# Opening LayerNorm and in_proj two chunks at a time, and the quantised weight prepared and first used at the last in_proj

## The chip, the cores and the metric

The kernel runs on all eight cores of one Trainium2 chip. Each core does the same work on its own four sequences; nothing passes between cores. The metric is the time of an execution on the device, in microseconds, that of the slowest core; the median of three executions is taken.

## What is computed

32 sequences of 512 token ids go through an embedding, a state-space block and a linear layer with quantised operands, each behind a LayerNorm and with a residual. Cut to what matters:

```python
h = table[x] * keep_mask[x]                           # 256 wide
n = layernorm(h)
u, res = split(n @ in_proj_w.T, 512)                  # 512 + 256
u = causal_depthwise_conv4(u) + conv_b
delta = softplus(u @ dt_proj_w.T + dt_proj_b)
g = u * sigmoid(delta)
y = scan(state * 0.9 + g * 0.1)                       # along the tokens
h = h + y @ out_proj_w.T + res
n2 = layernorm(h)
xq, xs = mx_quantize(n2)                              # blocks of 32, nearest point of the FP6 grid
wq, ws = mx_quantize(ffn_w)                           # 256 x 256, the same rule
h = h + (xq * xs) @ (wq * ws).T + ffn_b
```

## The kernel before, in words

A core takes its sequences (s = 0 to 3) one behind the other, each as four chunks of 128 tokens (c = 0 to 3). GpSimd gathers table rows, ScalarE multiplies them by the mask (`mask_rows`), the first LayerNorm makes `n1`, and TensorE turns it to channels. Every large product runs as three passes of split numbers: an operand is rounded to a high part (`..._hi`, by ScalarE) and the rest is kept as a low part (`..._lo`, by VectorE or GpSimd); hi x hi, lo x hi and hi x lo are summed in PSUM.

- in_proj gives u in four blocks m of 128 channels, one PSUM bank each. The first tap of the convolution is ScalarE's (`first_tap(s, m)`), the three others are VectorE's (`convolve`), which writes u to SBUF. `u_bank_free` holds in_proj(3,2) and in_proj(3,3) back until the convolutions of (3,0) and (3,1) have read their banks (`u_ready`).
- `split_u` makes `u_hi` on ScalarE and `u_lo` on GpSimd; dt_proj follows on TensorE, tanh on ScalarE, the product with u on VectorE (`gate`), `split_g` makes `g_hi` and `g_lo`. out_proj's results are scanned by VectorE (`scan`), and `merge` sums the scan with the residual part of in_proj (TensorE); `add_h` adds h.
- The second LayerNorm's result is quantised on VectorE: `block_max`, `block_scale`, `inverse_scale`, `round_to_grid`, `dequantise`. It is turned on TensorE and split (`xT_hi`, `xT_lo`), `linear(s)` multiplies it with the weight, GpSimd adds the bias to h ahead of that (`add_bias`), VectorE adds the linear result (`add_linear`), and it is stored.

The weight of the linear layer is rounded to its FP6 grid on the chip, once: `weight_neighbours` (8 VectorE operations: scale, two candidates by way of 8-bit floats), `compare_weight` (3), `choose_weight` (3), each counted by `ffn_step`. TensorE turns the result (`transpose_weight`), ScalarE moves it out of PSUM (`linear_hi`: `ffn_hi` and `ffn_T`), GpSimd makes `ffn_lo` (`linear_lo`).

Every engine has a list of calls at the end of its block, written by hand. It runs them in this order, and each call waits on semaphores for what it needs. So an instruction that waits holds everything behind it on its engine.

In the opening, sequence 0 goes in two parts: chunks 0 to 2, and chunk 3 (`first_part`). VectorE computes the LayerNorm's moments (`nm`, minus the mean; `ve`, variance plus epsilon), GpSimd the inverse root (a power) and `nmr`, their product. Statistics of sequence 1 are taken on VectorE between the convolutions of sequence 0.

Of the kernel before, what the change touches and what calls it, by code (L numbers as in the profile page):

```python
# [49 lines left out]
WARM_UP = 9  # L50


def lm_tower_kernel(nc, x, table, in_wT, small, dt_wT, out_wT, ffn_w, ffn_b, out):
# [14 lines left out]
    with ExitStack() as ctx:  # L68
# [1448 lines left out]
```

## Time and profile before

| | us |
|---|---|
| runs of the kernel | 156.28, 154.77, 155.36 |
| median | 155.36 |
| the profiled execution | 156.21 |
| its span, slowest core (core 4) | 154.4 |
| spans of the eight cores | 151.3 to 154.4 |
| TensorE busy in that span | 137.3 (89%) |
| VectorE busy | 119.2 (77%) |
| ScalarE busy | 83.1 (54%) |
| GpSimd busy | 92.0 (60%) |

The profiled execution's time is 1.8 us longer than its span, which goes from the first instruction to the last. A share of busy time is a mean over stages with different limits; what counts is which engine is waited for in a stage, and that is read from the timelines. PE is TensorE, PEld its weight loads, DVE VectorE, ACT ScalarE, POOL GpSimd, SP the queue that issues most transfers.

### The profile page before, as it was taken

The page shows a single profiled execution, that of the slowest core. Times are in us where ns is not written, and L with a number is a line of the kernel's source. Part 1 is how long each engine was busy: PE and PEld are TensorE (multiplying, and loading weights), DVE is VectorE, ACT ScalarE, POOL GpSimd, SP SyncE. Part 2 cuts the span into 40 slices and gives each one's busy share as a digit, 9 for nine tenths or more (in the row PEclk, how much of TensorE's full clock was granted, in tenths as well). Part 3 has the DMA queues.
Part 4 walks back from the last instruction along what each step waited for, and adds up shares of the span by engine and source line. Part 5 has one row for each costly group of instructions (what it writes and reads, how often), then busy time and mean ns, then how long its engine had stood idle before and what let it go on. Part 6 is the DMA issues. An engine that isn't in the chain of part 4 may idle for free.

```text
span 154.4 us, 2180 instructions; the slowest of 8 cores (151.3 to 154.4 us)
## 1 busy us (share of the span) xinstructions
PE 137.3 (89%) x772; PEld 118.3 (77%) x772; DVE 119.2 (77%) x204; ACT 83.1 (54%) x160; POOL 92.0 (60%) x102
## 2 busy tenths in 40 slices
PE   0075999499999999999999999999999989999892
PEld 0074978378878889878779688988999989999571
DVE  0049689997799998999999944799999355997932
ACT  3073686194999765459872349553432396005530
POOL 5769969597799870839993613639436175040260
PEclk9999599978999999999999999999999999999999
DMA  4879931001300011000000000000300000030016
GB/s 41 239 155 214 285 87 39 2 0 47 94 0 4 0 38 34 0 0 0 0 0 4 0 0 0 0 0 4 136 0 0 0 4 2 0 140 0 2 57 215
DMA packets 5019, 7.12 MB, mean 46 GB/s; under 512 B 784, under 2 KB 3728, under 8 KB 5008
## 3 DMA queue, kind: packets, MB, share of 16 engines
q1 hardware_dynamic: 4240, 4.87, 11.3%
q0 software_dynamic: 768, 2.11, 5.7%
q8 instruction: 6, 0.10, 0.3%
q14 instruction: 5, 0.04, 0.1%
HBM read 4.88 MB, written 2.10 MB: 45 GB/s over the span
## 4 chain that ended last, share of the span: by engine, by line
PE 65%; DVE 20%; ACT 5%; DMA 4%; issue 2%; POOL 2%; SPq 0%; DVEq 0%; ACTq 0%; POOLq 0%
DVE u L838 8%; DMA g<-in_wT 4%; PE psZ L1212 3%; PE psT L1212 3%; PE psZ L1206 3%; PE psT L1207 3%; PE psT L1206 3%; PE psT L1278 2%; PE psT L1277 2%; PE psT L1281 2%; PE psZ L1207 2%; PE psZ L1381 2%; PE psU L1191 2%; PE psU L1184 2%; PE psU L1185 2%
## 5 line engine op out<-in xcount | busy, mean ns | idle before, releaser
L838 DVE SCALAR_TENSOR_TENSOR u<-psU,smalls,u 128x511 f32<-128x511 f32 (+2 forms) x36 | 25.8, 744 | 2.8 <-ACT u L558 2.3
L365 POOL TENSOR_TENSOR u_lo<-u,u_hi 128x512 fp32r<-128x512 f32 x16 | 21.5, 1356 | 9.8 <-ACT u_hi L565 9.5
L371 POOL TENSOR_TENSOR g_lo<-g,g_hi 128x512 fp32r<-128x512 f32 x12 | 16.7, 1403 | 13.5 <-ACT g_hi L576 13.5
L322 POOL DMA_INDIRECT rows<-table,ids x16 | 17.0, 1063 | 5.0 <-issue 3.7
L565 ACT ACTIVATE u_hi<-u 128x512 fp32r<-128x512 f32 x16 | 10.0, 629 | 15.8 <-DVE u L838 15.5
L558 ACT ACTIVATE u<-psU,smalls 128x512 f32<-128x512 f32 x12 | 9.2, 777 | 7.7 <-PE psU L1191 6.6
L1206 PE MATMUL psZ<-u_hi,dt_hi 128*128 128x512 f32 x24 | 9.8, 407 | 2.2 <-ACT u_hi L565 2.2
L1392 PE MATMUL psZ<-ident 128*128 128x128 f32 x18 | 3.9, 409 | 8.7 <-DMA rows<-table,ids 8.7
L800 DVE BATCH_NORM_STATS2 stats<-rows 128x6 f32<-128x256 f32 x8 | 3.1, 418 | 9.9 <-ACT rows L516 9.9
L1392 PEld LDWEIGHTS psZ<-ident 128*128 128x128 f32 x18 | 3.8, 320 | 8.6 <-issue 8.6
L1206 PE MATMUL psT<-u_hi,dt_hi 128*128 128x512 f32 x24 | 9.9, 412 | 0.0
L1207 PE MATMUL psT<-u_hi,dt_lo 128*128 128x512 f32 x24 | 9.8, 407 | 0.0
L1277 PE MATMUL psT<-g_hi,ow_hi 128*128 128x512 f32 x24 | 9.6, 400 | 0.0
L1297 PE MATMUL psO<-in_hi,nT_hi 128*128 128x256 f32 x32 | 9.5, 298 | 0.0
L1278 PE MATMUL psT<-g_hi,ow_lo 128*128 128x512 f32 x24 | 9.5, 396 | 0.0
L1281 PE MATMUL psT<-g_lo,ow_hi 128*128 128x512 f32 x24 | 9.5, 396 | 0.0
L1207 PE MATMUL psZ<-u_hi,dt_lo 128*128 128x512 f32 x24 | 9.5, 396 | 0.0
L395 POOL TENSOR_TENSOR rstd<-ve,neg_half 128x2 f32<-128x2 f32 x2 | 2.3, 1150 | 11.4 <-DVE ve L908 11.4
L1299 PE MATMUL psO<-in_hi,nT_lo 128*128 128x256 f32 x32 | 9.0, 281 | 0.0
L1298 PE MATMUL psO<-in_lo,nT_hi 128*128 128x256 f32 x32 | 9.0, 281 | 0.0
L1212 PE MATMUL psT<-u_lo,dt_hi 128*128 128x512 f32 x24 | 8.9, 415 | 0.0
L1184 PE MATMUL psU<-nT_hi,in_hi 128*128 128x512 f32 x22 | 8.9, 403 | 0.0
(197 smaller groups left out, 455.0 us busy)
## 6 DMA issues: line engine op xcount, KB each, us to landing
dt_stage<-dt_wT SPq DMA_DIRECT2D x4, 256.0 KB, 4.5
out<-h SPq DMA_DIRECT2D x2, 512.0 KB, 2.9
g<-in_wT SPq DMA_DIRECT2D x1, 768.0 KB, 6.4
ow_stage<-out_wT SPq DMA_DIRECT2D x1, 512.0 KB, 6.3
out<-h SPq DMA_DIRECT2D x2, 256.0 KB, 2.2
rows<-table,ids POOLq DMA_INDIRECT x16, 3.4
h<-ffn_w SPq DMA_DIRECT2D x1, 256.0 KB, 7.7
out<-dt_stage SPq DMA_DIRECT2D x1, 256.0 KB, 2.6
```

Source lines behind the costliest of these rows:

```text
L322: pool.indirect_dma_start(out=rows[:, s, c, :], out_offset=None, in_=table, in_offset=at).then_inc(done, 16)
L365: pool.tensor_tensor(u_lo[:, m, :], u[:, m, :], f32(u_hi[:, m, :]), ALU.subtract).then_inc(u_lo_ready[m], 1)
L371: pool.tensor_tensor(g_lo[:, m, :], g[:, m, :], f32(g_hi[:, m, :]), ALU.subtract).then_inc(g_lo_ready[m], 1)
L565: act.activation(u_hi[:, m, :], u[:, m, :], ACT.Copy).then_inc(u_hi_ready[m], 1)
L838: dve.scalar_tensor_tensor(u[:, m, back:T], u_psum_tile(s, m)[:, 0:T - back], conv_w[:, m, TAPS - 1 - back:TAPS - back], u[:, m, back:T], ...
L1184: pe.matmul(u_psum_tile(s, m), in_hi[:, k, o], nT_hi[:, s % 2, k, :], start=(k == 0), stop=False)
L1206: pe.matmul(z_psum_tile(m), dt_hi[:, k, o], u_hi[:, k, :], start=(k == 0), stop=False)
L1207: pe.matmul(z_psum_tile(m), dt_lo[:, k, o], u_hi[:, k, :], start=False, stop=False)
L1212: ins = pe.matmul(z_psum_tile(m), dt_hi[:, k, m * P:(m + 1) * P], u_lo[:, k, :], start=False, stop=(k == M - 1))
L1277: pe.matmul(psT[:, d, :], ow_hi[:, k, o], g_hi[:, k, :], start=(k == 0), stop=False)
L1278: pe.matmul(psT[:, d, :], ow_lo[:, k, o], g_hi[:, k, :], start=False, stop=False)
L1281: ins = pe.matmul(psT[:, d, :], ow_hi[:, k, o], g_lo[:, k, :], start=False, stop=(k == M - 1))
```

## The change

Opening. `first_part` is now chunks 0 and 1, then 2 and 3. In each part VectorE normalises the first chunk and ScalarE the second. The in_proj weight comes in two transfers (k = 0, 1) and is split k by k, both low parts by VectorE, none by GpSimd. The small parameters come by ScalarE's queue. TensorE starts its warm-up passes (8, before 9) behind the first gathered chunk, runs two more between the parts (`keep_clock`), and interleaves in_proj of all four m with the two parts, where before all of m = 0 came first. GpSimd issues all four gathers of sequence 1 behind `first_n1` = 2 (before, two came straight behind those of sequence 0 and two behind `in_lo`), and takes the moments of sequence 1 (`moments1`) from VectorE. The loads of the out_proj weight, the bias and the linear weight wait for later events.

```diff
         def first_part(part):
-            return slice(0, C - 1) if part == 0 else slice(C - 1, C)
+            return half_span(part)
...
+            sp.wait_ge(gathered[1][1], 16 * C // 2)
             sp.dma_start(ow_stage[:], out_wT.rearrange("(k p) o -> p k o", p=P)).then_inc(ow_loaded, 16)
             sp.dma_start(bias[:], ffn_b.partition_broadcast(P)).then_inc(bias_loaded, 16)
+            sp.wait_ge(dt_lo_ready, M)
             sp.dma_start(fw, ffn_w.rearrange("(t p) k -> p t k", p=P)).then_inc(ffn_loaded, 16)
...
+            def moments1():
+                pool.wait_ge(aggr1_done, 1)
+                pool.tensor_tensor(ve1[:], mv1[:, :, 1], eps[:], ALU.add).then_inc(var1_ready, 1)
+                pool.tensor_tensor(nm1[:], mv1[:, :, 0], minus_1[:], ALU.mult).then_inc(nm1_ready, 1)
...
             gather(0, range(C))
-            gather(1, range(0, 2))
             pool.wait_ge(const_ready, 7)
             first_inverse_root(0)
             first_inverse_root(1)
-            pool.wait_ge(in_hi_ready, 1)
-            pool.tensor_tensor(in_lo[:, 1, :], in_stage[:, 1, :], f32(in_hi[:, 1, :]),
-                               ALU.subtract).then_inc(in_lo_ready[1], 1)
-            gather(1, range(2, C))
+            pool.wait_ge(first_n1, 2)
+            gather(1, range(0, C))
             dt_proj_lo(0)
             dt_proj_lo(1)
             gather(2, range(0, 1))
-            pool.wait_ge(bias_loaded, 16)

             split_u(0, 0)
             gather(2, range(1, 2))
             split_u(0, 1)
             dt_proj_lo(2)
+            moments1()
             inverse_root1(1)
...
+            def first_normalise(part):
+                c = first_part(part).stop - 1
+                act.wait_ge(first_nmr, part + 1)
+                normalise_chunk(0, c, n1[:, c, :], h[:, 0, c, :]).then_inc(first_n1_by_act if part == 0 else n1_ready, 1)
...
+            keep_clock(psZ[:, 0, 0:P], WARM_UP)
+            first_to_channels(0)
+            keep_clock(psZ[:, 0, 0:P], 2)
+            first_in_proj_hi(0, 0)
+            first_in_proj_hi(0, 1)
+            first_to_channels(1)
+            first_in_proj_hi(0, 2)
+            first_in_proj_hi(0, 3)
+            for m in range(M):
+                first_in_proj_lo(0, m)
+                first_in_proj_hi(1, m)
+                first_in_proj_lo(1, m)
```

VectorE at the end of the opening, before: the moments (L810, L811), the third and fourth convolution (L838; one convolution is three rows, of 511, 510 and 509 columns), then the weight.

```order
L807 BN_AGGR mv<-stats 128x2 x4
L810 TENSOR_SCALAR nm<-mv 128x4
L811 TENSOR_SCALAR ve<-mv 128x4
L838 SCALAR_TENSOR_TENSOR u<-psO,smalls,u 128x511
L838 SCALAR_TENSOR_TENSOR u<-psO,smalls,u 128x510
L838 SCALAR_TENSOR_TENSOR u<-psO,smalls,u 128x509
L838 SCALAR_TENSOR_TENSOR u<-psO,smalls,u 128x511
L838 SCALAR_TENSOR_TENSOR u<-psO,smalls,u 128x510
L838 SCALAR_TENSOR_TENSOR u<-psO,smalls,u 128x509
L756 TENSOR_REDUCE amax<-h 128x16
L759 TENSOR_SCALAR bscale<-amax 128x16
L762 RECIPROCAL brecip<-bscale 128x16
```

The same place in the changed kernel; L815 and L822 are the statistics of sequence 1, L843 is `nT_lo` of sequence 1, L863 the gates.

```order
L854 SCALAR_TENSOR_TENSOR u<-psU,smalls,u 128x509
L815 BN_STATS stats<-rows 128x6 x2
L854 SCALAR_TENSOR_TENSOR u<-psO,smalls,u 128x511
L854 SCALAR_TENSOR_TENSOR u<-psO,smalls,u 128x510
L854 SCALAR_TENSOR_TENSOR u<-psO,smalls,u 128x509
L815 BN_STATS stats<-rows 128x6 x2
L822 BN_AGGR mv<-stats 128x2 x4
L854 SCALAR_TENSOR_TENSOR u<-psO,smalls,u 128x511
L854 SCALAR_TENSOR_TENSOR u<-psO,smalls,u 128x510
L854 SCALAR_TENSOR_TENSOR u<-psO,smalls,u 128x509
L843 TENSOR_TENSOR nT_lo<-psU,nT_hi 128x1024
L863 SCALAR_TENSOR_TENSOR g<-psZ,u 128x512 x2
```

The moments are gone from VectorE, and the eight steps of the weight no longer stand between the fourth convolution and `nT_lo`.

The weight. `weight_neighbours` now stands behind `split_nT(3)` on VectorE, `compare_weight` between `gate(2,1)` and `gate(2,2)`, `choose_weight` behind `gate(2,3)`. `transpose_weight` follows out_proj(2) on TensorE, and `linear(0)` follows in_proj(3,3), where it stood ahead of in_proj(3,0). `linear_hi` and `linear_lo` now follow `split_u(3,1)` on ScalarE and GpSimd; GpSimd's `add_bias(1)` stays ahead of that. Two calls of last_dt_proj move ahead of `merge(2)`, and `add_linear(0)` moves between convolve(3,2) and convolve(3,3). The steps' tiles move to other places (the weight itself to the upper half of `dt_stage`), h2 of sequence 2 lies in `ow_stage`, and `add_h(2)` has no wait for the first store any more.

```diff
-            weight_neighbours()
...
-            compare_weight()
...
-            choose_weight()
...
             split_nT(3)
+            weight_neighbours()
             split_xT(0)
             gate(2, 0)
             gate(2, 1)
+            compare_weight()
             gate(2, 2)
             block_max(1)
             gate(2, 3)
+            choose_weight()
+            dve.wait_ge(ffn_step, 14)
             block_scale(1)
             inverse_scale(1)
             round_to_grid(1)

             convolve(3, 0, 0, 1, 0, 1, 1)
             dequantise(1)
-            add_linear(0)
             scan(2, 0)
             scan(2, 1)
-            convolve(3, 2, 2, 3, 2, 3, 3)
+            convolve(3, 2, 2, 2)
+            add_linear(0)
+            convolve(3, 3, 3, 3)
...
-            linear(0)

             in_proj_hi(3, 0)
             in_proj_hi(3, 1)
             in_proj_lo(3, 0)
             in_proj_lo(3, 1)
             out_proj(2)
+            transpose_weight()
             in_proj(3, 2)
             in_proj(3, 3)
+            linear(0)
             last_dt_proj(0, 0, (0, 1))
             last_dt_proj(1, 0, (0, 1))
+            last_dt_proj(0, 1, (0, 1))
+            last_dt_proj(1, 1, (0, 1))
             merge(2, 0)
             merge(2, 1)
             transpose_all_xd(1)
-            last_dt_proj(0, 1, (0, 1))
-            last_dt_proj(1, 1, (0, 1))
```

VectorE between `nT_lo` of sequence 3 (L827) and the first convolution of sequence 3 (L838), before:

```order
L827 TENSOR_TENSOR nT_lo<-psU,nT_hi 128x1024
L946 TENSOR_TENSOR xT_lo<-psU,xT_hi 128x1024
L847 SCALAR_TENSOR_TENSOR g<-psZ,u 128x512 x2
L847 SCALAR_TENSOR_TENSOR g<-psT,u 128x512
L913 TENSOR_REDUCE amax<-n 128x32
L847 SCALAR_TENSOR_TENSOR g<-psT,u 128x512
L919 TENSOR_SCALAR bscale<-amax 128x32
L925 RECIPROCAL brecip<-bscale 128x32
L932 SCALAR_TENSOR_TENSOR q<-n,brecip 128x1024
L838 SCALAR_TENSOR_TENSOR u<-psU,smalls,u 128x511
```

The same place in the changed kernel, from compare on (L793 to L796; `xT`, `linear_copy` and `dt_stage` are homes of the weight's steps); the eight rows of `weight_neighbours`, `xT_lo` and two gates stand ahead of it.

```order
L793 TENSOR_TENSOR linear_copy<-xT,dt_stage 128x512
L794 TENSOR_TENSOR xT<-xT,dt_stage 128x512
L796 SCALAR_TENSOR_TENSOR linear_copy<-xT,linear_copy 128x512
L863 SCALAR_TENSOR_TENSOR g<-psT,u 128x512
L927 TENSOR_REDUCE amax<-n 128x32
L863 SCALAR_TENSOR_TENSOR g<-psT,u 128x512
L801 TENSOR_TENSOR xT<-xT,linear_copy 128x512
L803 TENSOR_TENSOR dt_stage<-dt_stage,xT 128x512
L805 SCALAR_TENSOR_TENSOR dt_stage<-dt_stage,bscale 128x512
L933 TENSOR_SCALAR bscale<-amax 128x32
L939 RECIPROCAL brecip<-bscale 128x32
L946 SCALAR_TENSOR_TENSOR q<-n,brecip 128x1024
```

Ahead of the convolution stand the six operations shown, and eight more ahead of these rows.

TensorE from the last in_proj (L1185, L1191) on, before; L1243 to L1245 are last_dt_proj:

```order
L1185 MATMUL psU<-nT_hi,in_lo 128x512
L1184 MATMUL psU<-nT_hi,in_hi 128x512
L1185 MATMUL psU<-nT_hi,in_lo 128x512
L1191 MATMUL psU<-nT_lo,in_hi 128x512 x2
L1243 MATMUL psZ<-u_hi,dt_hi 128x256
L1244 MATMUL psZ<-u_hi,dt_lo 128x256
L1245 MATMUL psZ<-u_lo,dt_hi 128x256
```

And now, with the first passes of `linear(0)` (L1374 to L1376):

```order
L1208 MATMUL psU<-nT_hi,in_lo 128x512
L1207 MATMUL psU<-nT_hi,in_hi 128x512
L1208 MATMUL psU<-nT_hi,in_lo 128x512
L1214 MATMUL psU<-nT_lo,in_hi 128x512 x2
L1374 MATMUL psO<-ffn_hi,xT_hi 128x256
L1375 MATMUL psO<-ffn_lo,xT_hi 128x256
L1376 MATMUL psO<-ffn_hi,xT_lo 128x256
```

The linear layer of sequence 0 stands where last_dt_proj began, and holds it back until the weight's halves are there.

## Rows read from the trace of the kernel before

**Rows 1.** Cores: span and mean granted TensorE clock.

```profile
core 0: 151.4 us, clock 1.000
...
core 4: 154.4 us, clock 0.978
```

**Rows 2.** Core 4 by stage: length, PE, PEld, DVE, ACT, POOL busy, clock, DMA, GB/s.

```profile
13.00:18.70 5.70, 4.34 (x20) 3.71 (x21) 4.92 (x8) 3.35 (x7) 5.20 (x5) 0.73 0.90 241
...
67.70:97.70 30.00, 29.56 (x163) 24.98 (x162) 24.32 (x37) 20.51 (x40) 17.26 (x19) 1.00 0.00 1
```

**Rows 3.** The page's costliest groups: busy time, mean ns of one; idle before.

```profile
L365 POOL TENSOR_TENSOR u_lo<-u,u_hi 128x512 fp32r<-128x512 f32 x16 | 21.5, 1356 | 9.8 <-ACT u_hi L565 9.5
...
L322 POOL DMA_INDIRECT rows<-table,ids x16 | 17.0, 1063 | 5.0 <-issue 3.7
```

**Rows 4.** Timeline, core 4, opening: start, duration, instruction, [idle before].

```profile
12.67 0.66 POOL L328 TENSOR_TENSOR rstd<-ve,neg_half 128x1 f32<-128x1 f32 x1
...
25.65 2.41 DVE L810 TENSOR_SCALAR nm<-mv 128x4 f32<-128x4 f32 x1
...
28.04 4.53 DVE L838 SCALAR_TENSOR_TENSOR u<-psO,smalls,u 128x511 f32<-128x511 f32 x6
...
39.30 0.39 PE L1184 MATMUL psU<-nT_hi,in_hi 128*128 128x512 f32 x1
```

**Rows 5.** Timeline, core 0, end of the opening.

```profile
23.96 0.38 DVE L810 TENSOR_SCALAR nm<-mv 128x4 f32<-128x4 f32 x1
...
24.32 4.53 DVE L838 SCALAR_TENSOR_TENSOR u<-psO,smalls,u 128x511 f32<-128x511 f32 x6
...
29.05 0.20 POOL L358 TENSOR_TENSOR nmr<-nm,rstd 128x4 f32<-128x4 f32 x1
...
32.75 1.00 ACT L551 ACTIVATE nT_hi<-psU 128x1024 fp32r<-128x1024 f32 x1
...
34.79 1.20 DVE L827 TENSOR_TENSOR nT_lo<-psU,nT_hi 128x1024 fp32r<-128x1024 f32 x1
...
36.14 0.47 PE L1184 MATMUL psU<-nT_hi,in_hi 128*128 128x512 f32 x1 [0.71 <-DVE nT_lo L827]
```

**Rows 6.** Timeline of VectorE, core 4, up to the fourth sequence's first convolutions.

```profile
87.56 1.19 DVE L827 TENSOR_TENSOR nT_lo<-psU,nT_hi 128x1024 fp32r<-128x1024 f32 x1
...
91.06 1.22 DVE L946 TENSOR_TENSOR xT_lo<-psU,xT_hi 128x1024 fp32r<-128x1024 f32 x1 [2.31 <-ACT xT_hi L602]
...
96.91 1.22 DVE L913 TENSOR_REDUCE amax<-n 128x32 f32<-128x1024 f32 x1 [1.30 <-ACT n L596]
...
99.09 0.96 DVE L919 TENSOR_SCALAR bscale<-amax 128x32 f32<-128x32 f32 x1
...
101.64 4.29 DVE L838 SCALAR_TENSOR_TENSOR u<-psU,smalls,u 128x511 f32<-128x511 f32 x6
```

**Rows 7.** Timeline of VectorE, core 4, steps of the weight where they stood.

```profile
32.49 0.68 DVE L756 TENSOR_REDUCE amax<-h 128x16 f32<-128x512 f32 x1
...
36.48 0.41 DVE L773 CAST h<-q 128x512 f32<-128x512 fp8e4 x1
...
55.30 0.68 DVE L779 TENSOR_TENSOR xT<-xd,h 128x512 f32<-128x512 f32 x1
...
63.90 1.81 DVE L788 TENSOR_TENSOR h<-h,xT 128x512 f32<-128x512 f32 x1
```

**Rows 8.** Timeline of GpSimd, core 4.

```profile
63.88 2.99 POOL L371 TENSOR_TENSOR g_lo<-g,g_hi 128x512 fp32r<-128x512 f32 x2
...
104.12 2.41 POOL L402 TENSOR_TENSOR h<-h,bias 128x1024 f32<-128x1024 f32 x1
```

**Rows 9.** Timeline, core 4, weight's move out of PSUM, linear, last in_proj.

```profile
74.34 0.58 ACT L505 ACTIVATE ffn_hi<-psO 128x512 fp32r<-128x512 f32 x1
...
95.43 0.28 PE L1351 MATMUL psO<-ffn_hi,xT_hi 128*128 128x256 f32 x1
...
106.72 0.40 PE L1184 MATMUL psU<-nT_hi,in_hi 128*128 128x512 f32 x1
```

More of the change, by code:

```diff
@@ L272, in _ @@
             sp.dma_start(ids[:], x).then_inc(ids_loaded, 16)
-            sp.dma_start(in_stage, in_wT.rearrange("(k p) o -> p k o", p=P)).then_inc(in_loaded, 16)
-            sp.dma_start(smalls[:], small).then_inc(small_loaded, 16)
+            for k in range(KD):
+                sp.dma_start(in_stage[:, k, :], in_wT[k * P:(k + 1) * P]).then_inc(in_loaded[k], 16)
             for half in range(2):
@@ L475, in _ @@
             split_u(3, 1)
+            linear_lo()
             split_u(3, 2)
@@ L704, in _ @@
             split_u(3, 1)
+            linear_hi()
             first_tap(3, 2)
@@ L816, in normalise_first, with first_split_nT @@
                                   ALU.mult).then_inc(first_n1, 1)
-            def first_split_nT():
-                for part in range(2):
-                    t = first_tokens(part)
-                    dve.wait_ge(first_nT_hi, part + 1)
-                    dve.tensor_tensor(nT_lo[:, 0, :, t], first_psum(part)[:, :, t], f32(nT_hi[:, 0, :, t]),
-                                      ALU.subtract).then_inc(first_nT_lo, 1)
+            def first_split_nT(part):
+                t = first_tokens(part)
+                dve.wait_ge(first_nT_hi, part + 1)
+                dve.tensor_tensor(nT_lo[:, 0, :, t], first_psum(part)[:, :, t], f32(nT_hi[:, 0, :, t]),
+                                  ALU.subtract).then_inc(first_nT_lo, 1)
             def split_nT(s):
@@ L872, in add_h @@
                 dve.wait_ge(merged[half], s + 1)
-                if half == 0 and s == 2:
-                    dve.wait_ge(stored[0], 16)
                 cs = half_span(half)
@@ L1080, in _, with keep_clock, first_to_channels @@
         def _(pe):
[L1082 to L1093 removed]
+            def keep_clock(to, count):
+                for _ in range(count):
+                    pe.matmul(to, ident[:], ident[:], start=True, stop=True)
+            def first_to_channels(part):
+                for c in range(C)[first_part(part)]:
+                    if c % 2 == 0:
+                        pe.wait_ge(first_n1, part + 1)
+                    elif part == 0:
+                        pe.wait_ge(first_n1_by_act, 1)
+                    else:
+                        pe.wait_ge(n1_ready, 1)
+                    for k in range(KD):
+                        ins = pe.transpose(first_psum(part)[:, k, c * P:(c + 1) * P], n1[:, c, k * P:(k + 1) * P],
+                                           ident[:])
+                ins.then_inc(first_turned, 1)
             def psU_convolved(s):
@@ L1389, in _ @@
             pe.wait_ge(ident_ready, 1)
-            pe.wait_ge(first_gathered[1], 16)
-            for _ in range(WARM_UP):
-                pe.matmul(psZ[:, 0, 0:P], ident[:], ident[:], start=True, stop=True)
-            first_to_channels()
-            first_in_proj()
-            for m in range(1, M):
-                in_proj(0, m)
+            pe.wait_ge(first_gathered[0], 16)
+            keep_clock(psZ[:, 0, 0:P], WARM_UP)
[10 more added lines that the diff above has]
+                first_in_proj_lo(1, m)
             pe.wait_ge(first_nT_lo, 2)
```

164 lines of the change are left out of this document (81 added, 83 removed).

## The prediction

> **What bounds the kernel now.** I read the cores first. The slowest, core 4, spans 154.4 us, core 0 spans 151.4 us [rows 1]. In_proj of the second sequence starts on TensorE at 39.30 us on core 4 [rows 4] and at 36.14 us on core 0 [rows 5]. From there to the end it is 115.1 us on core 4 (154.4 - 39.30) and 115.3 us on core 0 (151.4 - 36.14). So the 3 us between them lie ahead of that point, and everything behind it takes the same time on both.
>
> The stages of core 4 come next [rows 2]. Between 67.70 and 97.70 us TensorE is busy for 29.56 of 30.00 us at full granted clock: there the time is TensorE's instruction stream itself, and whatever makes that stream wait is paid in full at the end. In the opening the picture is another one: TensorE is busy 4.34 of 5.70 us, the granted clock averages 0.73 (a mix of the two levels, 2.4 and 1.2 GHz), GpSimd is busy 5.20 of 5.70.
>
> The third view is the timeline of VectorE ahead of the last in_proj [rows 6]. It finishes `nT_lo` of sequence 3 at 87.56 + 1.19 = 88.75 us after a stretch with next to no idle time, then has holes (2.31 us ahead of `xT_lo`, 1.30 us ahead of the block maximum), and starts convolve(3,0) and (3,1) at 101.64 us. Those are what in_proj(3,2) and (3,3) need: `u_bank_free` makes them wait for `u_ready[0]` and `u_ready[1]`. The pair takes 4.29 us and ends at 105.93; TensorE, held by its own stream, comes to in_proj(3,2) at 106.72 [rows 9]. The convolutions are just 0.8 us ahead of the need for them. That is all the slack the late half of this change has to live on.
>
> **The opening.** On core 4 VectorE's four-number `nm` took 2.41 us [rows 4]; the same instruction took 0.38 us on core 0 [rows 5]. Convolve(0,2) and (0,3) follow at 28.04 instead of 24.32, 3.7 us later: 2.0 of it is this wait behind GpSimd's multiplications, the other 1.7 had come in before it, in the stage with the low clock. The change hands `nm` and `ve` of sequence 1 to GpSimd, so this wait can't happen on VectorE. It also takes eight weight steps from between convolve(0,3) and `nT_lo`: on core 0 `nT_hi` is done at 32.75 + 1.00 = 33.75 and `nT_lo` starts only at 34.79, so 1.04 us come free there.
>
> What takes over is GpSimd. All four gathers of sequence 1 now stand behind `first_n1` = 2, which I put at 13.9 us (the last inverse root ends at 12.67 + 0.66 = 13.33 [rows 4], and a normalisation is behind it). Then come six gathers in all (1.06 us each plus about 0.2 of issue, 7.5 us [rows 3]), three `dt_lo` and two `u_lo` (1.3 us each at their least, 6.5 us; the mean of `u_lo` is 1.36 [rows 3]), and moments, inverse root and `nmr`, about 1.8: 13.9 + 15.8 = 29.7. On core 0 before it was 29.05 + 0.20 = 29.25. So I take 36.14 - 1.04 + 0.3 = 35.4 us for in_proj(1), the same on every core, and **-3.9 us** for the slowest. In_lo, which GpSimd loses, goes to VectorE in a place where it waits for statistics; at nothing, and about 1 us if that cover is gone. If the clock still falls on one die the 1.7 us stay, and it is -2.2. No row shows the new interleaved first in_proj, so the gain stands between -2.2 and -3.9; I take the far end because core 0 shows the opening without either disturbance.
>
> **The weight's steps on VectorE.** The twelve large operations and two small ones leave places at 32 to 37 us, 54 to 56 and 63 to 67 us [rows 7] and now stand between 88.75 and convolve(3,0). The neighbours took 32.49 to 36.89, 4.4 us, and some 0.8 of that is a wait inside it; I take 3.5. Compare is three operations of 0.68 each, 2.0 us, choose likewise 2.0 if nothing contends. What they leave behind gains little: convolve(2,0), the first of the long busy stretch, waits for ScalarE's first tap and that for TensorE, and not for the weight.
>
> From 88.75: neighbours 3.5, `xT_lo` 1.2, two gates 1.3, compare 2.0, gate 0.7, block maximum 1.2, gate 0.7, choose 2.0, scale 0.45, reciprocal 0.35, rounding 1.2, together 14.6, so convolve(3,0) would start at **103.35** with all the old holes filled.
>
> That isn't all, since VectorE and GpSimd wait for each other. The second operation of choose took 1.81 us where its like takes 0.68 [rows 7], just as GpSimd's two `g_lo` ran 63.88 to 66.87, at 1.5 each [rows 8]. The tiny block scale took 0.96 us beside another `g_lo` [rows 6]. Instructions that read PSUM (the convolutions, gates, scans) don't show it. In the new place compare meets the first `g_lo` (1.3 us), the middle of choose the fourth (about 0.9 left), and the scale or the rounding meets `add_bias`, 2.41 us [rows 8], which GpSimd starts right behind the fourth `g_lo` at about 103.5. That is 4.6 us in turns, and convolve(3,0) starts at **107.95** instead of 101.64.
>
> The Trainium skill, "GPSIMD Engine Reference", section "8. Key points", says that GpSimd shares its SBUF interfaces with VectorE, with contention for VectorE instructions in a 2-port performance mode or with two SBUF inputs. By that rule the two-input operations of choose and the rounding would still meet `g_lo` and `add_bias`, some 3.3 of the 4.6 us, and the one-input scale would not: 160.6 us. The scale at 0.96 us speaks against the exception.
>
> **TensorE behind it.** `linear(0)`, 24 passes from 95.43 to 98.30, no longer stands ahead of in_proj(3,0); so out_proj(2) is over by about 104.5 instead of 106.72. The transposes of the weight follow, about 0.5 us, and hide. Then TensorE waits for `u_ready[0]`: 107.95 + 2.85 = 110.8, an idle stretch of about 5.8 us; the second comes at 112.25. Then `linear(0)` wants the weight's halves. ScalarE: `u_hi` 0.63, then the two moves of `linear_hi`, 1.06 [rows 9], done at 113.95. GpSimd: `u_lo` of (3,1) from 112.9, 1.36, and some 0.7 behind VectorE's dequantise, 114.95; `linear_lo` of the same shape, 1.3: 116.25. The linear layer takes 2.87 us: over at **119.1**. Before, all of this was over when in_proj(3,3) ended: 106.72 + 2.8 = 109.5. That is **+9.6 us** on a stream that has no idle time to give it back from: the two last_dt_proj calls that moved ahead of merge(2) only change places behind the wait, and add_linear(0) between the last convolutions waits for the late linear layer, too.
>
> What I cost at nothing: the later load of the weight (wanted at 88, with no transfer under way near it), the bias and out_proj weights (wanted after 38), the dropped wait for the first store, the other homes of the tiles. GpSimd's `linear_lo` leaves a place where GpSimd was not waited for.
>
> **The sum.** The profiled execution took 156.21 us for a span of 154.4, 1.8 around it. It is 0.85 us above the median of 155.36, and within the runs shown. 154.4 - 3.9 + 9.6 + 1.8 = **161.9 us**.
>
> **The rivals.**
>
> *B, the turns cost nothing there.* GpSimd's work could fall beside VectorE's PSUM-reading instructions, the gates and the convolutions. Then convolve(3,0) starts at 103.35, `u_ready[1]` is at 107.65, `u_hi` 108.3, `u_lo` 109.65, `linear_lo` 110.95, the linear layer over at 113.8, +4.3: 156.2 - 3.9 + 4.3 = 156.6. For it speaks that compare's operations ran at 0.68 in the old place; against it that four `g_lo` and `add_bias` are 7.6 us of GpSimd in a window of 15.
>
> *C, the other side: the weight hides.* VectorE carried 9.5 us of weight work ahead of 68 us and is rid of it. If this brings its long busy stretch forward by 3 us and more, the steps sit in the holes, convolve(3,0) starts by about 100.2, and TensorE finds both the convolutions and `linear_lo` ready (by 107.8). That point decides. Then only the opening is left, with 0.35 us more at the transposes: 152.6. Against it is that the busy stretch starts on a tap that TensorE releases.
>
> *D, A with the clock.* The stage with the low clock cost 0.27 of 5.70 us, 1.5 us, after TensorE had stood in short stretches. Two idle stretches of TensorE near 107 and 115 could each bring that: +3.0, 164.9. The row speaks for it only in the opening, where TensorE had done little before.
> The Trainium skill, "TensorE: Matmul & The Clock Gate", section "HAM oscillation — how this bites in real kernels", says that gaps in matmul work put the clock back to half. By that rule D would be the likelier one; the late stages of before have no gap to show it.
>
> **How the numbers follow.** A 0.50, B 0.20, C 0.16, D 0.14. I forecast A's 161.9. One per cent, 1.55 us, is about what a measurement of this kernel can tell from no change. C is faster (0.16). B lies within 1% of 155.36 for the most part (0.14) and a little above it for the rest (0.06); A and D are slower, so slower has 0.70. The range goes from below B, 155.5, to D, 165.0, and takes in A with the opening's smaller gain, 163.6; it leaves out C and little else.
>
> **What would show it.** In the changed kernel's timeline: in_proj(1,0) at about 35.4 us on all cores (opening); from there everything shifted alike up to `nT_lo` of sequence 3, near 85; convolve(3,0) 19 us behind the end of that `nT_lo` where before it was 12.9 (14.6 would be B); choose's operations and the scale well over 0.68 and 0.45; TensorE idle for 5 us and more ahead of in_proj(3,2), released by VectorE, and again ahead of the linear layer, released by GpSimd's `ffn_lo`. The forecast is wrong if VectorE gets to `nT_lo` of sequence 3 some 3 us earlier than the opening alone explains, or if TensorE doesn't idle there.

## The result, and the profile after

| | before | changed |
|---|---|---|
| median, us | 155.06 | 163.07 |
| lowest to highest of 4 | 154.10 to 156.28 | 162.37 to 164.19 |
| profiled execution, us | 156.21 | 162.95 |
| its slowest core, us | 154.4 (core 4) | 161.1 (core 1) |

The changed kernel is slower: 1.0507 times the kernel before, with a 95% interval of 1.045 to 1.0564. The forecast was 161.9 us, slower, by the chain called A. Some executions of a kernel fall in a slower state, with one die at a lower clock; the ratios here leave these out, and of the medians in the table below only those of `linear_fill` and `old_opening_hole` hold any (0.2 us at most).

The cores of the changed kernel (span, mean granted clock), against [rows 1]. The eight spans go from 159.7 to 161.1 us, 1.4 us apart, where they were 3.1 us apart; core 1 is the slowest now:

```profile
core 0: 159.8 us, clock 0.979
...
core 1: 161.1 us, clock 0.978
```

VectorE of the changed kernel on core 1, from `nT_lo` of sequence 3 to the first convolution, against [rows 6]. L794 belongs to compare, L805 is the last of choose, L933 the block scale:

```profile
85.47 1.19 DVE L843 TENSOR_TENSOR nT_lo<-psU,nT_hi 128x1024 fp32r<-128x1024 f32 x1
...
89.86 1.22 DVE L960 TENSOR_TENSOR xT_lo<-psU,xT_hi 128x1024 fp32r<-128x1024 f32 x1
...
92.79 1.78 DVE L794 TENSOR_TENSOR xT<-xT,dt_stage 128x512 f32<-128x512 f32 x1
...
99.34 1.67 DVE L805 SCALAR_TENSOR_TENSOR dt_stage<-dt_stage,bscale 128x512 f32<-128x512 f32 x1
...
101.05 2.24 DVE L933 TENSOR_SCALAR bscale<-amax 128x32 f32<-128x32 f32 x1
...
104.86 4.28 DVE L854 SCALAR_TENSOR_TENSOR u<-psU,smalls,u 128x511 f32<-128x511 f32 x6
```

`nT_lo` ends at 86.66 us and the convolution begins 18.20 us later; it was 12.89 us before (88.75 to 101.64). The neighbours fill the time between the first two rows, compare and choose the other holes of [rows 6], and three operations are far over their price: 1.78 and 1.67 us for what takes 0.68, and 2.24 for a scale of 32 numbers a partition.

GpSimd of the same core stands beside just these:

```profile
92.42 1.60 POOL L380 TENSOR_TENSOR g_lo<-g,g_hi 128x512 fp32r<-128x512 f32 x1 [5.01 <-ACT g_hi L587]
...
98.95 1.51 POOL L380 TENSOR_TENSOR g_lo<-g,g_hi 128x512 fp32r<-128x512 f32 x1 [0.91 <-ACT g_hi L587]
...
100.42 2.82 POOL L412 TENSOR_TENSOR h<-h,bias 128x1024 f32<-128x1024 f32 x1
...
109.88 2.06 POOL L374 TENSOR_TENSOR u_lo<-u,u_hi 128x512 fp32r<-128x512 f32 x1 [0.16 <-ACT u_hi L576]
...
111.90 1.27 POOL L344 TENSOR_TENSOR ffn_lo<-ffn_T,ffn_hi 128x512 fp32r<-128x512 f32 x1
```

The scale runs from 101.05 to 103.29 and `add_bias` (L412) from 100.42 to 103.24: they end together. L794, begun at 92.79, has a `g_lo` up to 94.02 beside it, and L805, begun at 99.34, one up to 100.46. `u_lo` at 109.88 takes 2.06 us where the one ahead of it took 1.28; VectorE's dequantise runs beside it, from 109.05 to 110.80. `linear_lo` (L344), behind it, is over at 113.17.

TensorE: in_proj(1,0), in_proj(3,2) (L1207), the first pass of `linear(0)` (L1374), the first of last_dt_proj (L1266):

```profile
37.17 0.39 PE L1207 MATMUL psU<-nT_hi,in_hi 128*128 128x512 f32 x1
...
107.75 0.79 PE L1207 MATMUL psU<-nT_hi,in_hi 128*128 128x512 f32 x1 [5.21 <-DVE u L854]
...
113.42 0.36 PE L1374 MATMUL psO<-ffn_hi,xT_hi 128*128 128x256 f32 x1 [0.19 <-POOL ffn_lo L344]
...
116.37 0.28 PE L1266 MATMUL psZ<-u_hi,dt_hi 128*128 128x256 f32 x1
```

TensorE stands 5.21 us for VectorE's convolution, and begins `linear(0)` when GpSimd has `ffn_lo`. For that it stands only 0.19 us (0.2 to 1.3 us on the other cores), since in_proj(3,3), at a fallen clock, ends at 113.23. Last_dt_proj in the kernel before, on core 4:

```profile
109.53 0.28 PE L1243 MATMUL psZ<-u_hi,dt_hi 128*128 128x256 f32 x1
```

Last_dt_proj starts 79.20 us behind in_proj(1,0); before it was 70.23 (39.30 to 109.53). That is **+8.97 us**. From last_dt_proj to the end it is 44.7 us (161.1 - 116.37), before 44.9 (154.4 - 109.53): nothing of it comes back. In front of in_proj(1,0) the slowest core gained 39.30 - 37.17 = **2.13 us**. 154.4 - 2.13 + 8.97 is 161.2, and the span is 161.1. The profiled execution of before was 1.15 us over its median, though. Between the medians there are 8.0 us, and that leaves about 1 us for the opening.

The stages of the same core, columns as in [rows 2]:

```profile
13.00:18.70 5.70, 5.15 (x28) 5.03 (x29) 3.05 (x9) 2.59 (x6) 3.53 (x5) 1.00 0.43 117
...
90.00:100.00 10.00, 10.00 (x43) 7.81 (x43) 9.81 (x12) 7.43 (x13) 5.21 (x4) 1.00 0.00 0
...
100.00:112.00 12.00, 6.79 (x24) 5.24 (x23) 11.83 (x13) 2.95 (x5) 6.65 (x5) 0.76 0.00 0
...
112.00:118.00 6.00, 5.81 (x41) 5.02 (x41) 4.54 (x6) 1.41 (x2) 2.45 (x2) 0.91 0.01 3
```

The opening's clock is full now (it was 0.73). Behind the idle stretch it falls: 0.76 on the mean of 100 to 112 us, 0.91 after that.

### The profile page after: what moved, and what is told of

The parts are those of the page before. It is cut to its first block, busy times and chain, and to the rows that moved or that the text cites. A ratio compares the mean times of both kernels' runs of the same rounds, so it can differ in the third digit from the quotient of the medians.

```text
span 161.1 us, 2224 instructions; the slowest of 8 cores (159.7 to 161.1 us)
## 1 busy us (share of the span) xinstructions
PE 139.9 (87%) x792; PEld 120.1 (75%) x792; DVE 116.7 (72%) x202; ACT 83.7 (52%) x162; POOL 89.4 (55%) x104
## 4 chain that ended last, share of the span: by engine, by line
PE 50%; DVE 22%; POOL 13%; issue 6%; DMA 5%; ACT 3%; DVEq 0%; ACTq 0%; POOLq 0%
DVE u L854 6%; POOL rows L326 5%; DMA rows<-table,ids 3%; POOL u_lo L374 2%; POOL dt_lo L338 2%; PE psU L1207 2%; PE psZ L1404 2%; PE psU L1214 2%; PE psU L1208 2%; PE psZ L1235 2%; DMA ids<-x 2%; PE psO L1404 2%; PE psO L1320 2%; PE psO L1321 2%; PE psO L1322 2%
## 5 line engine op out<-in xcount | busy, mean ns | idle before, releaser
L380 POOL TENSOR_TENSOR g_lo<-g,g_hi 128x512 fp32r<-128x512 f32 x12 | 15.9, 1342 | 10.4 <-ACT g_hi L587 10.4
L1207 PE MATMUL psU<-nT_hi,in_hi 128*128 128x512 f32 x20 | 9.0, 451 | 5.2 <-DVE u L854 5.2
L1104 PE MATMUL psZ<-ident 128*128 128x128 f32 x20 | 4.8, 428 | 8.1 <-DMA rows<-table,ids 8.1
L1104 PEld LDWEIGHTS psZ<-ident 128*128 128x128 f32 x20 | 4.5, 331 | 8.0 <-issue 8.0
L523 ACT ACTIVATE rows<-rows 128x256 f32<-128x256 f32 x16 | 7.8, 506 | 2.9 <-DMA rows<-table,ids 2.9
L1207 PEld LDWEIGHTS psU<-nT_hi,in_hi 128*128 128x128 f32 x20 | 4.3, 215 | 6.5 <-DVE u L854 5.4
L539 ACT ACTIVATE n<-rows,nmr,rstd 128x256 f32<-128x256 f32 x14 | 7.4, 591 | 3.3 <-POOL nmr L367 2.4
```

The costliest lines, as they stand in the source:

```text
L380: pool.tensor_tensor(g_lo[:, m, :], g[:, m, :], f32(g_hi[:, m, :]), ALU.subtract).then_inc(g_lo_ready[m], 1)
L1207: pe.matmul(u_psum_tile(s, m), in_hi[:, k, o], nT_hi[:, s % 2, k, :], start=(k == 0), stop=False)
```

## The experiments

All times are medians, and the ratio is to runs of the kernel before beside them on the same chip. Their median lay between 155.06 and 156.07 us, so kernels are compared by the ratio and not by the first column. "Last_dt behind in_proj" is the one number that I compare across kernels: the time from in_proj(1,0) to the first last_dt_proj on the slowest core of the profiled execution. What is left behind it is 44.6 to 45.0 us in all kernels but `fill_busy`, where it is 45.7 on the two slowest cores and 44.9 to 45.1 on the six others.

| kernel | us | ratio to before (95%) | in_proj(1,0) | last_dt behind in_proj |
|---|---|---|---|---|
| before | 155.06 | 1 | 39.30 | 70.23 |
| changed | 163.07 | 1.0507 (1.045 to 1.0564) | 37.17 | 79.20 |
| opening_only | 155.08 | 0.9949 (0.9915 to 0.9982) | 38.21 | 70.35 |
| weight_only | 164.70 | 1.0568 (1.0511 to 1.0625) | 38.62 | 79.16 |
| old_opening_hole | 156.34 | 1.0042 (0.9993 to 1.0091) | 39.45 | 70.48 |
| dve_back | 160.78 | 1.0290 (1.0227 to 1.0353) | 37.51 | 76.77 |
| dve_back_busy | 158.92 | 1.0237 (1.017 to 1.0303) | 37.28 | 75.28 |
| bias_later | 162.49 | 1.0426 (1.0362 to 1.0489) | 36.38 | 78.55 |
| linear_fill | 160.83 | 1.0326 (1.0249 to 1.0403) | 36.91 | 77.21 |
| fill_busy | 158.29 | 1.0162 (1.0096 to 1.0229) | 35.97 | 74.92 |
| fill_busy_bias | 157.75 | 1.0152 (1.0078 to 1.0225) | 36.95 | 73.94 |
| after_busy | 164.67 | 1.0585 (1.0514 to 1.0656) | 36.72 | 80.68 |
| both_early | 154.27 | 0.9936 (0.9897 to 0.9976) | 37.40 | 70.52 |
| both_early_gather | 153.47 | 0.9863 (0.9811 to 0.9915) | 35.72 | 70.56 |

**The two halves apart.** `opening_only` takes the weight's part of the change back, with its tiles; only `h2` of sequence 2 stays in `ow_stage`. The heart of its edit:

```diff
             convolve(0, 3, 3, 3)
+            weight_neighbours()
             split_nT(1)
...
-            weight_neighbours()
             split_xT(0)
...
             dequantise(1)
+            add_linear(0)
...
+            linear(0)
             in_proj_hi(3, 0)
```

> The opening of the change, with the weight's steps, its tiles and the linear layer where they stood before. Theory (the opening gains, the weight loses): in_proj(1,0) at 35.5 to 37.5 us on all cores but for the eight weight steps that stand ahead of it again, the rest as before, 152 to 154 us, ratio 0.98 to 0.99. Rival (the opening's gain is only that one core was disturbed in the profile of before): 155, ratio 1.00.

`weight_only` is the other half, the weight's part in the kernel before:

```diff
-            weight_neighbours()
             split_nT(1)
...
             split_nT(3)
+            weight_neighbours()
             split_xT(0)
```

> The kernel before with the weight's part of the change alone (steps, tiles, linear layer, h2 of sequence 2). Theory: +8.5 to +10 us, 164 to 165. Rival (opening and weight hurt each other): clearly under 161.

The weight's part costs 8.9 us alone (79.16 against 70.23) as in the whole change. The opening gave 0.5% where I had put 1 to 2%: the slowest core came to in_proj(1,0) at 38.21 us, and the others at 36.1 to 37.8, with the weight's steps ahead of `nT_lo` again.

**What the opening is worth.**

```diff
-            weight_neighbours()
             split_nT(1)
...
             scan(0, 1)
+            weight_neighbours()
             compare_weight()
```

> The kernel before with one call moved: weight_neighbours from ahead of nT_lo of sequence 1 to behind scan(0). Theory (of the opening's gain the part that counts is that the weight's steps leave nT_lo's way): in_proj(1,0) about 1 us earlier than before on the undisturbed cores, ratio 0.99 to 0.995. Rival (the new opening itself gains): ratio 1.00.

A miss. Seven cores come to in_proj(1,0) at 34.5 to 36.6 us, so the steps did leave the way. Core 4 has the wait of [rows 4] again, and it sets the time:

```profile
25.83 2.40 DVE L810 TENSOR_SCALAR nm<-mv 128x4 f32<-128x4 f32 x1
...
39.45 0.40 PE L1184 MATMUL psU<-nT_hi,in_hi 128*128 128x512 f32 x1
```

A gain on the undisturbed cores is worth nothing while one core comes some 4 us later, 2.0 us of it (2.40 against 0.38 in [rows 5]) in this wait. The seven are no later than the undisturbed cores of the changed kernel (35.5 to 35.9 us on six of them): on such cores the new opening itself adds nothing to what the steps' leaving gives. What it adds is that none of its cores comes at 39 us (the latest is at 38.21, in `opening_only`). In the changed kernel the slowest core waits for something else; core 0 and core 1 show it (the last chunk's mask, `nmr` of sequence 1 and in_proj(1,0) on core 0; then the mask and `nmr` on core 1):

```profile
10.90 0.51 ACT L523 ACTIVATE rows<-rows 128x256 f32<-128x256 f32 x1 [1.14 <-DMA rows<-table,ids]
...
29.45 0.20 POOL L367 TENSOR_TENSOR nmr<-nm,rstd 128x4 f32<-128x4 f32 x1
...
35.64 0.40 PE L1207 MATMUL psU<-nT_hi,in_hi 128*128 128x512 f32 x1
```

```profile
12.50 0.51 ACT L523 ACTIVATE rows<-rows 128x256 f32<-128x256 f32 x1 [1.46 <-DMA rows<-table,ids]
...
30.97 0.20 POOL L367 TENSOR_TENSOR nmr<-nm,rstd 128x4 f32<-128x4 f32 x1
```

On core 1 the last chunk arrives 1.6 us later than on core 0 (mask at 12.50 against 10.90), `nmr` comes 1.52 us later and in_proj(1,0) 1.53. From its first gather of sequence 1 (14.58 and 16.17 us) to `nmr` GpSimd has no gap over 0.3 us on either core, so its queue carries a late arrival to the end undiminished. The delay begins at the first gather of sequence 0: its token ids are there 1.3 us later (it starts at 3.99 against 2.70 us). Why, no run shows.

**VectorE's place or the linear layer's.** `dve_back` moves VectorE's steps alone.

```diff
             scan(0, 1)
+            weight_neighbours()
+            compare_weight()
             gate(1, 0)
...
             split_nT(2)
+            choose_weight()
             gate(1, 2)
...
+            dve.wait_ge(ffn_step, 14)
...
             split_nT(3)
-            weight_neighbours()
             split_xT(0)
...
-            choose_weight()
-            dve.wait_ge(ffn_step, 14)
             block_scale(1)
```

> The changed kernel with VectorE's weight steps taken back ahead of the long busy stretch (neighbours and compare behind scan(0), choose behind split_nT(2)); TensorE, ScalarE and GpSimd keep the change's order, so linear(0) still stands behind in_proj(3,3) and wants linear_lo. Theory (VectorE's queue ahead of convolve(3,0) holds TensorE): convolve(3,0) about 13 us behind the end of nT_lo of sequence 3 instead of 18.2, no wait of TensorE for it; what is left is the wait of linear(0) for ffn_lo, near 108 instead of 113.2; 157.9 us. Rival (the linear layer's late place is the loss): 161 and more. Rival (all of it VectorE): 153.

Nearer the rival: 160.78 is 2.9 us over the theory. The convolutions are 13.95 us behind `nT_lo`, as expected but for a turn with `add_bias` that now falls on the rounding (L946). The linear layer still waits for `ffn_lo`, and then the clock falls. VectorE, GpSimd and TensorE in order of time:

```profile
99.07 2.30 DVE L946 SCALAR_TENSOR_TENSOR q<-n,brecip 128x1024 fp8e4<-128x1024 f32 x1
...
100.24 3.37 POOL L412 TENSOR_TENSOR h<-h,bias 128x1024 f32<-128x1024 f32 x1
...
101.29 4.27 DVE L854 SCALAR_TENSOR_TENSOR u<-psU,smalls,u 128x511 f32<-128x511 f32 x6
...
108.33 1.26 POOL L344 TENSOR_TENSOR ffn_lo<-ffn_T,ffn_hi 128x512 fp32r<-128x512 f32 x1
...
109.85 0.35 PE L1374 MATMUL psO<-ffn_hi,xT_hi 128*128 128x256 f32 x1 [2.56 <-POOL ffn_lo L344]
...
114.28 0.28 PE L1266 MATMUL psZ<-u_hi,dt_hi 128*128 128x256 f32 x1
```

The stage, columns as in [rows 2]:

```profile
110.00:115.00 5.00, 5.00 (x31) 5.00 (x32) 2.07 (x4) 0.63 (x1) 1.27 (x1) 0.66 0.01 3
```

`linear(0)` starts 72.34 us behind in_proj(1,0), 3.9 us earlier than in the changed kernel (76.25), but runs into a clock of 0.66 and takes 4.43 us instead of 2.95.

`dve_back_busy` keeps TensorE going in both gaps:

```diff
             transpose_weight()
+            for m in range(M):
+                pe.wait_ge(gated[m], 3)
+            keep_clock(psZ[:, 0, 0:P], 4)
             in_proj(3, 2)
             in_proj(3, 3)
+            keep_clock(psZ[:, 0, 0:P], 9)
             linear(0)
```

> The kernel of dve_back with 4 and 9 passes of the identity on TensorE in its two idle stretches, ahead of in_proj(3,2) and of linear(0); they add work that nobody uses. Theory (TensorE stands, its granted clock falls, and that costs 1.4 us behind it): clock 1.00 from 105 to 120 us, 159.4 us or 1.4 less than dve_back. Rival (the lower clock lies under other waits, or comes all the same): as dve_back, 160.8, or longer by the passes.

TensorE's second run of passes, `linear(0)` and last_dt_proj:

```profile
106.87 2.17 PE L1104 MATMUL psZ<-ident 128*128 128x128 f32 x18
...
109.61 0.36 PE L1374 MATMUL psO<-ffn_hi,xT_hi 128*128 128x256 f32 x1 [0.57 <-POOL ffn_lo L344]
...
112.56 0.28 PE L1266 MATMUL psZ<-u_hi,dt_hi 128*128 128x256 f32 x1
```

The stage, columns as in [rows 2]:

```profile
110.00:115.00 5.00, 5.00 (x44) 5.00 (x43) 3.55 (x5) 0.63 (x1) 1.29 (x1) 1.00 0.00 0
```

The passes (L1104) fill the gap, the clock stays at 1.00, and last_dt_proj comes at 75.28 instead of 76.77: the clock cost 1.5 us. The late linear layer alone then costs 75.28 - 70.23 = 5.05 us. That includes 1.07 us of the turn with `add_bias` (the convolutions come 13.96 us behind `nT_lo`, before 12.89), since `linear_lo` stands behind split_u(3,1).

**The linear layer out of the way.** `linear_fill` leaves VectorE's steps where the change put them:

```diff
+            linear_hi()
             split_u(3, 0)
             split_u(3, 1)
-            linear_hi()
...
             transpose_weight()
+            linear(0)
             in_proj(3, 2)
             in_proj(3, 3)
-            linear(0)
```

(with `linear_lo` on GpSimd likewise).

> The changed kernel with linear_hi and linear_lo ahead of split_u(3,0), and linear(0) between transpose_weight and in_proj(3,2), where TensorE stood idle. VectorE's steps stay where the change put them. Theory (5 us of the loss are linear(0) waiting behind in_proj(3,3) for operands made behind split_u(3,1), 3.9 are VectorE's): the linear layer runs in TensorE's idle time, last_dt_proj begins at 110 to 111 us instead of 116.5, 157 to 158 us. Rival (VectorE's queue is all of the loss): 162 and more.

It gained, but 3 us less than expected. GpSimd's `linear_lo`, and `linear(0)` and last_dt_proj on TensorE:

```profile
103.57 2.25 POOL L344 TENSOR_TENSOR ffn_lo<-ffn_T,ffn_hi 128x512 fp32r<-128x512 f32 x1 [0.55 <-ACT ffn_T L513]
...
106.08 0.55 PE L1374 MATMUL psO<-ffn_hi,xT_hi 128*128 128x256 f32 x1 [3.78 <-POOL ffn_lo L344]
...
114.12 0.28 PE L1266 MATMUL psZ<-u_hi,dt_hi 128*128 128x256 f32 x1
```

The stage, columns as in [rows 2]:

```profile
105.00:110.00 5.00, 3.92 (x18) 3.95 (x19) 4.93 (x7) 1.26 (x2) 2.47 (x3) 0.50 0.01 3
```

TensorE had stood 3.78 us, and the linear layer behind that ran at 0.50. `fill_busy` puts 15 passes into that gap:

```diff
             transpose_weight()
+            for m in range(M):
+                pe.wait_ge(gated[m], 3)
+            keep_clock(psZ[:, 0, 0:P], 15)
             linear(0)
```

> The kernel of linear_fill with 15 such passes ahead of linear(0), where TensorE stood 3.8 us. Theory (the clock, 0.50 between 105 and 110 us, ate the gain of linear_fill, since the linear layer and in_proj then lay on the path): last_dt_proj begins near 111.8 instead of 114.0 us, 158.5 us. Rival: as linear_fill, 160.8.

The same of this kernel:

```profile
101.19 3.51 PE L1104 MATMUL psZ<-ident 128*128 128x128 f32 x30
...
105.14 0.36 PE L1374 MATMUL psO<-ffn_hi,xT_hi 128*128 128x256 f32 x1 [0.44 <-POOL ffn_lo L344]
...
110.89 0.28 PE L1266 MATMUL psZ<-u_hi,dt_hi 128*128 128x256 f32 x1
```

The stage, columns as in [rows 2]:

```profile
105.00:110.00 5.00, 4.86 (x33) 4.52 (x34) 4.96 (x7) 1.58 (x3) 2.61 (x2) 1.00 0.00 0
```

77.21 becomes 74.92: the clock had cost 2.3 us here, and 1.4 to 2.6 on the eight cores (76.35 to 77.52 in `linear_fill`, 74.9 to 75.0 on all of them now). With VectorE's steps late, and the linear layer out of the way as far as it goes, 74.92 - 70.23 = 4.69 us are left. Not all of that is the convolutions': they begin at 103.67, and in_proj(3,2) could follow 2.89 us later as in the changed kernel, at 106.56, but `linear(0)` with its late operands holds it until 108.08. With the 5.05 of the linear layer's place the sum is 9.7; together they cost 8.97.

**The turns with GpSimd.** `bias_later` moves one call:

```diff
-            add_bias(1)
             split_u(3, 0)
             split_u(3, 1)
             linear_lo()
             split_u(3, 2)
             split_u(3, 3)
+            add_bias(1)
```

> The changed kernel with GpSimd's add_bias(1) moved behind linear_lo and split_u(3,3). Theory (turns between VectorE and GpSimd): the block scale falls from 2.24 to about 0.3 us, convolve(3,0) and all behind it come about 2 us earlier, 161 us. Rival (the long scale has another cause, the operations cost what they cost): unchanged, 163.

VectorE's scale and first convolution:

```profile
100.28 0.18 DVE L933 TENSOR_SCALAR bscale<-amax 128x32 f32<-128x32 f32 x1
...
102.03 4.28 DVE L854 SCALAR_TENSOR_TENSOR u<-psU,smalls,u 128x511 f32<-128x511 f32 x6
```

The stage, columns as in [rows 2]:

```profile
110.00:115.00 5.00, 4.41 (x25) 4.44 (x26) 2.38 (x4) 0.63 (x1) 1.62 (x2) 0.66 0.00 0
```

The scale falls from 2.24 to 0.18 us and the convolutions come 16.14 us behind `nT_lo` instead of 18.20. That much is shown. Of the 2.06 us only 0.65 arrive at last_dt_proj (78.55): `linear(0)` now meets a clock of 0.66. That is so on cores 0, 1 and 5. On the five others the clock falls already under in_proj(3,2) and (3,3), to 0.50 to 0.71 between 105 and 110 us, `linear(0)` is spared, and last_dt_proj comes at 77.1 to 77.4, so that about 2 us arrive. The slowest core is one of the three. In `fill_busy_bias` (10 passes, and the same move of `add_bias`), where the clock is full and the linear layer stands ahead of in_proj(3,2), it is 0.98 (73.94 against 74.92): there `linear_lo` is on the path, and takes 1.27 us instead of 2.27 beside VectorE.

> fill_busy (10 passes) with GpSimd's add_bias(1) moved behind split_u(3,3). Theory (turns with add_bias hold both the block scale, 2.25 us, and linear_lo): scale about 0.3 us, linear(0) from about 105, last_dt_proj from about 110.7 us; 157.3 us. Rival (add_bias costs nothing once linear(0) is out of the way): as fill_busy.

**The clock in the changed kernel as it is.** `after_busy` has 20 passes ahead of in_proj(3,2).

```diff
             transpose_weight()
+            for m in range(M):
+                pe.wait_ge(gated[m], 3)
+            keep_clock(psZ[:, 0, 0:P], 20)
             in_proj(3, 2)
```

> The changed kernel with 20 passes of the identity on TensorE, whose result nobody uses, in its idle stretch ahead of in_proj(3,2). Theory (the clock falls there but lies under linear(0)'s wait for ffn_lo): clock 1.00 around 107 us, in_proj(3,3) over about 2.5 us earlier, linear(0) waits that much longer for ffn_lo at 113; at most 0.5 us less, 162.6. Rival (the fallen clock is part of the loss as it stands): 160.5.

It came out slower, which neither side expected: 1.0585 against 1.0507. The intervals overlap (1.0514 to 1.0656 and 1.045 to 1.0564), so the ratios alone don't settle it; the trace is clearer. The passes and `linear(0)`:

```profile
101.94 4.63 PE L1104 MATMUL psZ<-ident 128*128 128x128 f32 x40
...
112.98 0.36 PE L1374 MATMUL psO<-ffn_hi,xT_hi 128*128 128x256 f32 x1 [2.56 <-POOL ffn_lo L344]
```

The stage, columns as in [rows 2]:

```profile
115.00:120.00 5.00, 5.00 (x35) 5.00 (x34) 2.27 (x3) 0.50 (x1) 1.27 (x1) 0.76 0.02 6
```

`linear(0)` and the same stage on core 0:

```profile
111.65 0.36 PE L1374 MATMUL psO<-ffn_hi,xT_hi 128*128 128x256 f32 x1 [2.56 <-POOL ffn_lo L344]
```

```profile
115.00:120.00 5.00, 5.00 (x45) 5.00 (x45) 3.24 (x4) 0.63 (x1) 1.49 (x2) 1.00 0.31 108
```

On core 6, the slowest, in_proj(3,2) and (3,3) do run fast, and then TensorE stands 2.56 us for `ffn_lo`, which comes no earlier (76.26 behind in_proj(1,0), in the changed kernel 76.25). The clock falls behind that wait instead: `linear(0)` takes 4.42 us instead of 2.95, the stretch from 115 to 120 us has 0.76, and last_dt_proj begins 1.5 us later. So it is on five of the eight cores (2, 3, 5, 6, 7). On cores 0, 1 and 4 the same wait left the clock at 1.00, and last_dt_proj comes at 79.2 as in the changed kernel. The metric takes the slowest core, which is one of the five. In the changed kernel the slow stretch lay in time that was lost anyway.

**A version that beats both.** `both_early` has the new opening, VectorE's steps as in `dve_back`, and the weight's turning, splitting and `linear(0)` where they stood before; `add_linear(0)` and the two calls of last_dt_proj go back with them.

```diff
             scan(0, 1)
+            weight_neighbours()
+            compare_weight()
             gate(1, 0)
...
             in_proj(2, 1)
+            transpose_weight()
             out_proj(1)
...
+            linear(0)

             in_proj_hi(3, 0)
```

> The changed opening; neighbours and compare behind scan(0), choose behind split_nT(2), and turning, splitting and linear(0) of the weight where they stood before. Theory (the opening gains a little, the weight's late place is the whole loss): in_proj(1,0) at 35.5 to 37.5 us, the rest 115.2 us, with 1.8 around: 152.5 to 154.5 us, ratio 0.98 to 0.995. Rival (steps of the weight cost the same wherever they stand): 157 and more.

`both_early_gather` moves one gather more, into a stretch where GpSimd waits:

```diff
             first_inverse_root(0)
+            gather(1, range(0, 1))
             first_inverse_root(1)
             pool.wait_ge(first_n1, 2)
-            gather(1, range(0, C))
+            gather(1, range(1, C))
```

> The kernel of both_early with the first gather of sequence 1 issued between the two first inverse roots, where GpSimd stood about 2 us. Theory (in the new opening GpSimd's queue up to nmr of sequence 1 sets in_proj(1,0)): nmr and in_proj(1,0) up to 1.2 us earlier, 153 to 153.5 us, ratio 0.985 to 0.99 to the kernel before. Rival (the transfers it adds ahead of the last chunk and the dt_proj weight give it back): as both_early, 154.3, ratio 0.994.

GpSimd's moved gather and `nmr`, and in_proj(1,0), on its slowest core, 3:

```profile
11.64 1.02 POOL L326 DMA_INDIRECT rows<-table,ids  x1
...
29.53 0.20 POOL L367 TENSOR_TENSOR nmr<-nm,rstd 128x4 f32<-128x4 f32 x1
...
35.72 0.39 PE L1207 MATMUL psU<-nT_hi,in_hi 128*128 128x512 f32 x1
```

The gather lies where the engine had stood; in_proj(1,0) of the slowest core comes at 35.72 instead of 37.40. Both came out as expected: 0.9936, and 0.9863 with the gather. Both intervals lie below 1, so both are faster than the kernel before, by 0.6 and 1.4%, and so than the changed one.

## Why the prediction came out as it did

**The mechanism** was A's in its two holds: the convolutions late by VectorE's queue with TensorE idle for them, then `linear(0)` held until `ffn_lo`. One of the signs that I had named missed: the second idle stretch of TensorE, ahead of the linear layer, was 0.19 us on core 1. A let in_proj(3,2) and (3,3) run at the full clock. They ran at a fallen one, as D has it, and ended at 113.23 us, when `ffn_lo` (113.17) was just there. With the clock kept full the stretch appears, 2.56 us in `after_busy`. That the fall cost nothing here was luck, and no part of the forecast. The median of 163.07 is 1.2 us over 161.9; between the profiled executions two terms were mis-sized, by +1.8 us in the opening and -0.6 behind it, and partly cancel.

**The opening** was the term that was wrong: -3.9 forecast, -2.1 measured between the slowest cores of the two profiled executions, and about -1 between the medians. `nmr` was put at 29.7 us and is over at 29.65 on core 0, in_proj(1,0) at 35.4 and is at 35.64 there. What failed is "the same on every core": I took the undisturbed core 0 for all, and the new chain through GpSimd passes on each core's own arrival of its last chunk, 1.6 us later on core 1. Six cores came to in_proj(1,0) at 35.5 to 35.9 us, the two others at 36.80 and 37.17, and the last one counts. The clock, my other end of the range, was full here.

**VectorE's steps**: 14.6 us of work plus 4.6 in turns were forecast, 18.20 measured. The operations fit (the neighbours, 86.58 to 89.94, are 3.4 us against 3.5). The turns on the rows above are 1.10, 0.99 and 2.06 us over the bare price, 4.15 against 4.6, and all the rest is 14.05 against 14.6. The largest, `add_bias` against the scale, was forecast and is shown by `bias_later`: 2.06 us. The Trainium skill, "GPSIMD Engine Reference", section "8. Key points", names VectorE instructions with two SBUF inputs, or in a 2-port performance mode, as those that contend with GpSimd. An operation of compare and one of choose, with two such inputs, agree (1.78 and 1.67 us). The scale has one tensor input and waited longest. Beside the forecast I had taken it out by the first case alone (160.6 us) and passed over the second. That was too narrow a reading of mine; in which mode the scale ran, no row shows.

**TensorE**: idle 5.8 us forecast, 5.21 measured; +9.6 forecast, +8.97 measured. The difference is the 1.0 us less on VectorE and 0.3 us more for the linear layer, from `ffn_lo` to last_dt_proj (3.20 against 2.87). I had both holds in one chain; what I didn't see is that either alone costs about five (5.05 and 4.69). So `dve_back`, without VectorE's part, gains 2.4 us (79.20 to 76.77), and 3.9 with the clock kept full, of the 5.21 that TensorE had stood.

**Rival B** is out: 14.6 us behind `nT_lo` was seen in no kernel with late steps (18.20, or 16.13 without `add_bias`). **Rival C**: the long busy stretch did not begin earlier, `nT_lo` of sequence 3 ended 49.49 us behind in_proj(1,0) (86.66 - 37.17) and 49.45 before (88.75 - 39.30); the weight didn't hide. **Rival D**: the clock fell as it said, to 0.76 on the mean of 100 to 112 us, after TensorE had stood 5.21 us. That agrees with the Trainium skill, "TensorE: Matmul & The Clock Gate", section "HAM oscillation — how this bites in real kernels", by which gaps in matmul work put the clock back to half. Its price was not the +3.0 of D: in_proj(3,2) and (3,3) with slow passes ended at 113.2, when `ffn_lo` came. It is paid where the slow passes are on the path: 1.5 us in `dve_back`, 1.4 to 2.6 in `linear_fill`.

## What to carry to other kernels

Before work is moved into the holes of an engine, count the slack of the next engine that waits on it: here 5.3 us of holes on VectorE had 0.8 us of slack behind them. An operand that three engines make in order (turn, move, split) can be late by its place on the last of them although the first is early, as in `dve_back`. And a hold of TensorE should be priced with the clock behind it: a repair that shortens one wait may give its gain back until the next wait is filled too.

## What the runs showed that I had not expected

Keeping TensorE busy in one wait made last_dt_proj 1.5 us later (80.68 against 79.20) on five of eight cores, and the kernel no faster: it moved the fall of the clock from a stretch that was lost anyway to one that was not. On the other three cores the same wait of 2.56 us left the clock full, so what one core's trace shows of the clock need not hold for its neighbours. A one-input operation on 128x32 numbers took 2.24 us, to the end of GpSimd's 2.82 us addition, and 0.18 without it.
